# Halved first tiles, high parts first in unit 1, x ahead of W in unit 2, and A0 times A1 in 256-column matmuls

## The diff under test

- The first W tile and the first x tile come as two DMAs each of one chunk, in the order W, x, W, x. ACT and DVE split them chunk by chunk, and PE does the 12 matmuls of chunk 0 and then the 12 of chunk 1.
- Unit 1 now does its 8 matmuls of high times high first, then low W, then low x, where it had waited for both low parts ahead of its first matmul.
- For unit 2, ACT and DVE split x ahead of W.
- The identity matmuls ahead of it are 13 where they were 16.
- The high and low part of A1 lie side by side for each chunk, and A0's high part is multiplied by both in one matmul of 256 columns; A0's low part times A1's high part stays a matmul of 128 columns. So g_mm has four matmuls a time where it had six.
- To stay within the number of semaphores, four of the sums t1 to t4 share one (t_done); their order on DVE is as it was.

```diff
-    lr_w = [sb(f"lr_w{i}", [P, HD], F32R) for i in range(2)]
+    lr_w_all = sb("lr_w", [P, 2 * HD], F32R)
+    lr_w = [lr_w_all[:, i * HD:(i + 1) * HD] for i in range(2)]
+
+    a1_split_in = lr_w_all[:, :].rearrange("p (c s n) -> p c s n", c=HC, s=2)
...
 
         sp.dma_start(ids[:, :, :], shared.ids_in).then_inc(ids_loaded, 16)
 
-        for u in range(4):
+        for c, w_sem, x_sem in ((0, w_half_loaded, x_half_loaded), (1, w_loaded[0], x_loaded[X11][0])):
+            sp.dma_start(w_raw[0][:, c:c + 1, :], unit_of(W[A11], 0)[:, c:c + 1, :]).then_inc(w_sem, 16)
+            sp.dma_start(x_raw[X11][:, c:c + 1, :], xT[0, 0, :, 0, c:c + 1, :]).then_inc(x_sem, 16)
+        for u in range(1, 4):
             if u == 2:
                 sp.wait_ge(w_hi_done, 2)
             if u == 3:
...
@@ -835,7 +864,7 @@
             act.wait_ge(a1_loaded, 16 * NB)
             if kh:
                 act.wait_ge(*unit_end(UNITS - 1))
-            act.copy(lr_w[0][:, :].rearrange("p (c b r) -> p c b r", c=HC, b=NB),
+            act.copy(a1_split_in[:, :, 0, :].rearrange("p c (b r) -> p c b r", b=NB),
                      a1_raw[:, :, kh * HC:(kh + 1) * HC, :].rearrange("p b c r -> p c b r")).then_inc(a1_hi_done, 1)
...
-        for n in range(-1, LAST + 1):
+        act.wait_ge(lo_half, EYE_HALF)
+        act.copy(w_hi[0][:, 0, :], w_raw[0][:, 0, :]).then_inc(hi_half, 1)
+        act.wait_ge(x_half_loaded, 16)
+        act.copy(b_hi[:, 0, :], x_raw[X11][:, 0, :]).then_inc(hi_half, 1)
+        act.wait_ge(presum_done, 1)
+        act.copy(w_hi[0][:, 1, :], w_raw[0][:, 1, :]).then_inc(w_hi_done, 1)
+        act.wait_ge(x_loaded[X11][0], 16)
+        act.copy(b_hi[:, 1, :], x_raw[X11][:, 1, :]).then_inc(x_hi_done, 1)
+
+        for n in range(0, LAST + 1):
...
             due = slot_due(n)
+            if n == 1:
+                x_split(*due)
             if n + 1 < LAST:
                 w_split(n + 1)
-            if due:
+            if due and n != 1:
                 x_split(*due)
...
+        def eye_half(c):
+            dve.wait_ge(*((w_loaded[0], 16) if c else (w_half_loaded, 16)))
+            dve.tensor_tensor(w_raw[0][:, c, c * P:(c + 1) * P], w_raw[0][:, c, c * P:(c + 1) * P], eye[:, :],
+                              ALU.add).then_inc(presum_done if c else lo_half, 1)
+
+        def w_half(c):
+            dve.wait_ge(*((w_hi_done, 1) if c else (hi_half, W_HALF)))
+            dve.tensor_tensor(w_lo[0][:, c, :], w_raw[0][:, c, :], w_hi[0][:, c, :].bitcast(F32), ALU.subtract
+                              ).then_inc(w_ready if c else lo_half, 1)
+
+        def x_half(c):
+            dve.wait_ge(*((x_hi_done, 1) if c else (hi_half, X_HALF)))
+            dve.tensor_tensor(b_lo[:, c, :], x_raw[X11][:, c, :], b_hi[:, c, :].bitcast(F32), ALU.subtract
+                              ).then_inc(x_ready if c else lo_half, 1)
+
...
         dve.wait_ge(eye_done, 2)
-
-        for n in range(-1, LAST + 1):
+        eye_half(0)
+        w_half(0)
+        eye_half(1)
+        x_half(0)
+        w_half(1)
+        x_half(1)
+        w_add(1)
+
+        for n in range(0, LAST + 1):
...
                 due = slot_due(n)
+                if n == 1:
+                    x_split(*due)
                 if n + 1 < LAST:
                     w_split(n + 1)
-                if due:
+                if due and n != 1:
                     x_split(*due)
...
         def g_mm(kh, j):
             pe.wait_ge(a1_ready, kh + 1)
             for c in (2 * j, 2 * j + 1):
-                for k, (a0, a1) in enumerate(((a0_hi, 0), (a0_hi, 1), (a0_lo, 0))):
-                    pe.matmul(j_ps[:, a1 * P:(a1 + 1) * P], a0[:, c, :], lr_w[a1][:, c * P:(c + 1) * P],
-                              start=(kh == 0 and c == 0 and k == 0), stop=(kh == 1 and c == HC - 1 and k > 0),
-                              skip_group_check=True)
-
-        def first_unit():
-
-            pe.wait_ge(w_hi_done, 1)
-            pe.wait_ge(x_hi_done, 1)
+                pe.matmul(j_ps[:, 0:2 * P], a0_hi[:, c, :], a1_split_in[:, c, :, :].rearrange("p s n -> p (s n)"),
+                          start=(kh == 0 and c == 0), stop=(kh == 1 and c == HC - 1), skip_group_check=True)
+                pe.matmul(j_ps[:, 0:P], a0_lo[:, c, :], a1_split_in[:, c, 0, :],
+                          start=False, stop=(kh == 1 and c == HC - 1), skip_group_check=True)
+
+        def first_units():
+
+            for c in range(2):
+                for w, x in ((w_hi, b_hi), (w_lo, b_hi), (w_hi, b_lo)):
+                    if x is b_lo:
+                        pe.wait_ge(*((x_ready, 1) if c else (lo_half, X_LO_HALF)))
+                    elif w is w_lo:
+                        pe.wait_ge(*((w_ready, 1) if c else (lo_half, W_LO_HALF)))
+                    elif c:
+                        pe.wait_ge(w_hi_done, 1)
+                        pe.wait_ge(x_hi_done, 1)
+                    else:
+                        pe.wait_ge(hi_half, X_HALF)
+                    for t in range(4):
+                        pe.matmul(y_ps[t][:, :], w[0][:, c, t * P:(t + 1) * P], x[:, c, :],
+                                  start=(c == 0 and w is w_hi and x is b_hi), stop=False)
+            pe.wait_ge(w_hi_done, 2)
+            pe.wait_ge(x_hi_done, 2)
             for w, x in ((w_hi, b_hi), (w_lo, b_hi), (w_hi, b_lo)):
                 if w is w_lo:
-                    pe.wait_ge(w_ready, 1)
+                    pe.wait_ge(w_ready, 2)
                 if x is b_lo:
-                    pe.wait_ge(x_ready, 1)
+                    pe.wait_ge(x_ready, 2)
                 for t in range(4):
                     for c in range(2):
-                        pe.matmul(y_ps[t][:, :], w[0][:, c, t * P:(t + 1) * P], x[:, c, :],
-                                  start=(c == 0 and w is w_hi and x is b_hi), stop=False)
+                        pe.matmul(y_ps[t][:, :], w[1][:, c, t * P:(t + 1) * P], x[:, 2 + c, :], start=False, stop=False)
 
         def wake():
 
             pe.wait_ge(eye_done, 2)
-            for _ in range(16):
+            for _ in range(13):
                 pe.matmul(j_ps[:, 0:P], eye[:, :], eye[:, :], start=True, stop=True)
 
         wake()
...
             if n == 0:
-                first_unit()
+                first_units()
                 continue
-            pe.wait_ge(w_ready, n + 1)
-            if g == 0:
-                pe.wait_ge(x_ready, 4 * q + j + 1)
-            for t in range(4):
+            if n > 1:
+                pe.wait_ge(w_ready, n + 1)
+                if g == 0:
+                    pe.wait_ge(x_ready, 4 * q + j + 1)
+            for t in range(4) if n > 1 else ():
```

More of the change, by code:

```diff
@@ L87, in unit_of @@
     return block[u // 2, :, u % 2 * 2:u % 2 * 2 + 2, :]
+T3, T2, T4, T1 = range(4)
 def one_level(nc, ctx, own, shared, xT, A0n, B0, W, A1, B1, yT):
@@ L101, in one_level @@
     BANKS, RAWS, STAGES = 5, 4, 4
+    W_HALF, X_HALF = 1, 2
+    EYE_HALF, W_LO_HALF, X_LO_HALF = 1, 2, 3
     def at(n):
@@ L179, in one_level, with t_due @@
     stk_at |= {unit(p, P7, 5): (2 * p + 1, 1) for p in range(PAIRS)}
+    def t_due(n):
+        p, o, u = at(n)
+        due = []
+        if o == (P1 if p else P2) and (1 if p else 3) <= u < (5 if p else 7):
+            due.append((T3, p, u - (1 if p else 3)))
+        if o == P2 and (1 if p else 4) <= u < (5 if p else 8):
+            due.append((T2, p, u - (1 if p else 4)))
+        if o == P6 and 1 <= u < 5:
+            due.append((T4, p, u - 1))
+        if o == P7 and 1 <= u < 5:
+            due.append((T1, p, u - 1))
+        return due
+    t_no = {use: i + 1 for i, use in enumerate(use for n in range(LAST) for use in t_due(n))}
     def slot_due(n):
@@ L322, in one_level @@
     eye_done = shared.eye_done
+    w_half_loaded = sem("w_half_loaded")
+    x_half_loaded = sem("x_half_loaded")
+    hi_half = sem("hi_half")
+    lo_half = sem("lo_half")
     j_base_done = sem("j_base_done")
@@ L333, in one_level @@
     x_ready = sem("x_ready")
[L334 to L337, removed]
+    t_done = sem("t_done")
     unit_done = sem("unit_done")
@@ L813, in x_split @@
             else:
-                act.wait_ge({P6: t2_done, P7: t3_done, P4: t4_done, P5: t1_done}[o], 4 * p + j + 1)
+                act.wait_ge(t_done, t_no[{P6: T2, P7: T3, P4: T4, P5: T1}[o], p, j])
             act.copy(b_hi[:, 2 * j:2 * j + 2, :], x_raw[i][:, 2 * j:2 * j + 2, :]).then_inc(x_hi_done, 1)
@@ L988, in t3 @@
             dve.wait_ge(x_loaded[X22][j], 16 * (p + 2))
-            dve.tensor_tensor(two(X12, j), two(X12, j), two(X22, j), ALU.subtract).then_inc(t3_done, 1)
+            dve.tensor_tensor(two(X12, j), two(X12, j), two(X22, j), ALU.subtract).then_inc(t_done, 1)
         def t2(p, j):
-            dve.wait_ge(t3_done, 4 * p + j + 1)
+            dve.wait_ge(t_done, t_no[T3, p, j])
             dve.wait_ge(x_ready, 4 * (p * PRODUCTS + P1) + j + 1)
-            dve.tensor_tensor(two(X11, j), two(X11, j), two(X12, j), ALU.subtract).then_inc(t2_done, 1)
```

(21 more changed lines are left out.)

## The program it belongs to

```python
# x: (8, 512, 2048); W: (2048, 2048); rank 16
Bx = einsum('bni,bri->bnr', x, L0_B[itok_3_7])
x  = x + einsum('bnr,bor->bno', Bx, L0_A[itok_3_7])
base = einsum('bsi,io->bso', x, W)
xr   = einsum('bsi,bir->bsr', x, lora_A[itok_0_15])
x  = x + base + einsum('bsr,bro->bso', xr, lora_B[itok_0_15])
```

## Baseline

| what | value |
|---|---|
| time, median of 3 runs (lowest to highest) | 1304.33 us (1303.61 to 1306.55) |
| the profiled execution's own time | 1304.33 us |
| its span, first to last instruction | 1302.6 us |
| granted TensorE clock, mean over the span | 1.000 |
| busy share of the span: PE, PEld, DVE, ACT, POOL | 99%, 82%, 73%, 35%, 12% |
| PE's share of the chain that ended last | 90% |
| first W load issued, DVE's identity on it begins | 1.33 us, 5.76 us |
| PE idle ahead of the first matmul of unit 0, waiting for ACT b_hi | 1.4 us |
| PE idle ahead of unit 2, waiting for DVE b_lo | 0.5 us |
| PE's longest total of waits for another engine (second part, DVE stage) | 1.7 us in 2 waits |

### Its profile

How to read it: one execution, slowest core, us unless ns; L and a number is a source line. 1 busy time by engine, 2 the same in 40 slices (tenths; PEclk the granted TensorE clock), 3 DMA queues, 4 the chain that set the end, 5 groups by cost and what they waited for, 6 DMA issues and landing times.

```text
span 1302.6 us, 15500 instructions
## 1 busy us (share of the span) xinstructions
PE 1292.0 (99%) x5716; PEld 1067.7 (82%) x5716; DVE 956.6 (73%) x1031; ACT 458.8 (35%) x540; POOL 161.5 (12%) x277
## 2 busy tenths in 40 slices
PE   8999999999999999999999999999999999999998
PEld 7888888888888888888888888887888888888776
DVE  4447766556785686877677866769898887778998
ACT  3322222222234422332232443334433344444451
POOL 3001120111033210001201100111100110100021
PEclk9999999999999999999999999999999999999999
DMA  8886977668999965668978473572965987868478
GB/s 275 277 291 202 315 256 222 230 218 291 348 392 234 296 219 200 211 224 290 371 241 310 162 259 117 191 254 97 263 226 203 367 263 209 229 168 266 122 194 211
DMA packets 87549, 316.33 MB, mean 243 GB/s; under 512 B 15650, under 2 KB 15650, under 8 KB 81074
## 3 DMA queue, kind: packets, MB, share of 16 engines
q1 hardware_dynamic: 61010, 246.44, 55.0%
q0 software_dynamic: 26464, 68.90, 19.1%
HBM read 213.48 MB, written 102.83 MB: 243 GB/s over the span
## 4 chain that ended last, share of the span: by engine, by line
PE 90%; DVE 5%; DMA 2%; issue 1%; ACT 1%; POOL 0%; DVEq 0%; SPq 0%; ACTq 0%
PE ps L1340 46%; PE ps L2517 34%; PE ps L1289 3%; PE ps L2466 2%; PE ps L1247 2%; DVE xq L2241 1%; PE ps L1268 1%; DMA out_y<-stage 1%; DVE b_lo L2260 1%; PE ps L2452 1%; DMA out_y<-stage_all 1%; DMA lr_more<-lrw 1%; DVE w_lo L2254 0%; PE ps L1312 0%; PE ps L1297 0%
## 5 line engine op out<-in xcount | busy, mean ns | idle before, releaser
L1340 PE MATMUL ps<-b_hi,w_hi 128*128 128x512 f32 x888 | 345.7, 389 | 0.5 <-DVE b_lo L980 0.5
L1340 PE MATMUL ps<-b_hi,w_lo 128*128 128x512 f32 x888 | 345.5, 389 | 0.0
L1340 PE MATMUL ps<-b_lo,w_hi 128*128 128x512 f32 x888 | 345.4, 389 | 0.0
L2517 PE MATMUL ps<-b_hi,w_hi 128*128 128x512 f32 x784 | 257.8, 390 | 1.9 <-DVE stage L2288 1.7
L2517 PE MATMUL ps<-b_lo,w_hi 128*128 128x512 f32 x784 | 259.3, 389 | 0.0
L2517 PE MATMUL ps<-b_hi,w_lo 128*128 128x512 f32 x784 | 257.5, 389 | 0.0
L1340 PEld LDWEIGHTS ps<-b_hi,w_hi 128*128 128x128 f32 x888 | 166.7, 188 | 35.5 <-issue 0.8
L1340 PEld LDWEIGHTS ps<-b_hi,w_lo 128*128 128x128 f32 x888 | 166.7, 188 | 34.7
L1340 PEld LDWEIGHTS ps<-b_lo,w_hi 128*128 128x128 f32 x888 | 166.7, 188 | 34.6
L2087 ACT CAST w_hi<-wq 128x1024 fp32r<-128x1024 f32 x98 | 103.3, 1054 | 209.0 <-PE ps L2517 196.0
L2517 PEld LDWEIGHTS ps<-b_hi,w_hi 128*128 128x128 f32 x784 | 147.0, 188 | 33.9 <-DVE stage L2288 2.9
(11 more groups left out here) (186 smaller groups left out, 1281.1 us busy)
## 6 DMA issues: line engine op xcount, KB each, us to landing
x_raw<-in_xT SPq DMA_DIRECT2D x56, 512.0 KB, 7.2
wq<-w_ops SPq DMA_DIRECT2D x28, 1024.0 KB, 5.5
w_raw<-in_W SPq DMA_DIRECT2D x55, 512.0 KB, 6.5
xq<-in_xT SPq DMA_DIRECT2D x44, 512.0 KB, 6.2
out_y<-stage POOLq DMA_DIRECT2D x38, 512.0 KB, 5.7
w_sum<-x_raw SPq DMA_DIRECT2D x24, 512.0 KB, 8.6
out_y<-stage_all POOLq DMA_DIRECT2D x48, 256.0 KB, 6.9
wq<-w_sum SPq DMA_DIRECT2D x12, 1024.0 KB, 6.9
```

Source lines behind the costliest of these rows:

```text
L1340: last = pe.matmul(bank[:, :], w[n % 2][:, c, t * P:(t + 1) * P], x[:, 2 * j + c, :], start=(j == 0 and c == 0 and w is w_hi and x is b_hi ...
L2517: last = pe.matmul(out, w[:, h, c, col:col + P], b[:, 2 * (q % 2) + c // 2, c % 2, :], start=(po in (Q1, Q2, Q5, Q3) and i == 0), stop=(i ...
```

## Timing with the edit

The edit hardly moved the run time (-0.18%).

The changed kernel takes 1302.23 us (median of 22 runs, 1301.34 to 1305.50) against 1304.76 us for the kernel before in the same calls: 2.53 us less. The ratio is 0.9982, 95% interval [0.9976, 0.9988]. Where PE leads or lags is read more finely from the traces than from these times; the two traces are compared at the same piece of work.

What follows compares the result with a forecast made beforehand. The prediction took PE to bound the kernel almost from end to end, 99% busy and 90% of the chain. Start 1.8, unit 2 0.5 and A0 times A1 1.8 sum to 4.1 us, giving 1300.3 us, range 1298.6 to 1303.0 us.

Steps and rivals of the forecast that it cites:

- the start: Start of PE's stream: half tiles let the first matmul begin near 6.5 us; gain capped at about 1.7 to 1.8 us.
- A0 times A1: Eight places: four matmuls take 0.47 us where six took 0.70 us, giving back 0.23 us each, 1.8 us in all.
- The step that failed: Behind the first matmul: unit 1 follows without a gap, and PE arrives at A0's matmuls near 17.5 us.
- x ahead of W: Ahead of unit 2: b_lo is made before W's low part, out of PE's way, saving 0.5 us more.
- a late x as a danger: Rival in the loads: shifted order delays A0 or x, eating all gain and 3 us more, 1307.3 us; slower got 0.04.
- PE's arrival at the A0 matmuls: After unit 1: PE used to arrive at 19.6 us and would now arrive near 17.5 us.
- the cast of half a tile: At the first tiles: it takes half as long as a full cast, which is 1.04 us.
- A0's load as the cap: After unit 1: A0's cast waits for its DMA until 16.86 us, capping the gain at about 1.7 to 1.8 us.
- The rival that matmuls of 256 columns would take twice as long as thought: In A0 times A1: 256-column matmuls take twice as long, leaving only the start's gain; no chance of its own given.
- All of it at the end: Later units: their loads have slack, so the whole 4.1 us gain should remain at the end.

## Looking back

### Why the forecast of the time held and its sum did not

The forecast was 1300.3 us, 1298.6 to 1303.0 us, from a sum of 4.1 us; measured were 1302.23 us, 2.53 us less than before, which is inside that range and 1.9 us slower than its likeliest value. The direction and the parts that gain were right, the size of the start was not: forecast at 2.3 us together with unit 2, it measured 1.15 us in one trace of the changed kernel and 0.62 us in another. That the time still fell inside the range owes something to the width of the range and nothing to this step.

**Main cause of the measured gain.** PE is the bound nearly throughout, and two things shortened its stream, the larger of them A0 times A1. A0 times A1 in four matmuls instead of six takes 0.40 us instead of 0.62 us in each of eight units: with only this part of the change PE was 1.59 us further ahead behind the eighth unit than at unit 2. That form took 1302.53 us against 1304.17 us, 1.6 us less in the median, with an interval that just reaches no change. The start brought unit 2 forward from 24.58 to 23.43 us in one trace and to 23.96 us in another. Together PE was 2.73 and 2.33 us ahead behind the eighth unit, and the time fell by 2.53 us (in a second, smaller set of runs 1303.42 against 1304.78 us, 1.4 us less). With A0 times A1 put back and only the start changed PE led by 0.81 us there, but the time (1304.11 against 1304.17 us) does not show it, so the start's part rests on the traces.

**The start, forecast at 1.8 us, and 0.5 us more at unit 2.** The first matmul was forecast near 6.5 us and came at 6.68 us. The step that failed is the one behind it: that unit 1 would follow without a gap and that PE would stand ready for the A0 matmuls near 17.5 us. PE waited 0.56 us (0.97 us in a second profiled execution of the same kernel, the second trace below) for x of unit 1, which came later because the first tiles were halved. With halved loads 1.69 to 1.77 MB were moved from 2 to 9 us in four traces, with whole ones 2.11 to 2.18 MB in four, at much the same busy share of the queue of SyncE's loads (81 to 83% against 83 to 89%). I had counted what half a load brings sooner and not what halving costs the loads behind it. With the first tiles loaded whole and everything else of the change kept, the first matmul came 0.56 us later, but unit 1 began without a gap and unit 2 at 22.79 us, 1.79 us sooner than before.

So the gain at the start needs no halved loads: with whole ones 1.17 us are won up to the first A0 matmul, by splitting and multiplying by chunks and by unit 1 taking high parts first, which no run separates, and 0.62 us by x ahead of W. Against that trace the halved loads took 0.6 and 1.2 us back. In the second trace of the changed kernel the first A0 matmul began at 19.43 us, just as before, so there x ahead of W was all that was left of the start. The forecast had named a late x as a danger, at a price of all the gain and 3 us more; it came true at a price of 0.6 to 1.2 us. Two smaller terms were off as well: PE's arrival at the A0 matmuls before was put at 19.6 us and is 19.43 us in the trace, and the cast of half a tile takes 0.62 us and not half of 1.04 us.

The Trainium skill, in "Perfetto Trace Analysis", section "DMA Optimizations", holds both sides of this: batching small transfers into larger ones, 2 KB into 4 KB or 8 KB for instance, can improve throughput, and splitting may let some work start sooner where the DMA engines are generally idle. Taken for the rows of a tile, which are 2 KB for half a tile here and 4 KB for a whole one, that makes the halves a poor bet, and the traces agree: SyncE's queue was 85% busy from 2 to 9 us in the kernel before, and with halves a byte took 13% more of the queue's packet time, W's first chunk was used 0.98 us sooner, and x of unit 1 was cast 0.7 to 1.6 us later.

Whether it is the packets of half a row or the two more issues that delay x is shown only in part. The first x tile speaks against the issues: whole, it was issued at 1.75 us and cast from 6.6 us, behind a wait of 0.22 us; its second half alone was issued at 2.68 us, 0.93 us later, and cast at 8.57 to 9.21 us in four traces, 2.0 to 2.7 us later. That it shared the queue with the loads of unit 1 may have delayed it too. With whole tiles and the loads of unit 1 issued 0.6 us later, x of unit 1 was still cast without a wait at 10.67 us; the changed kernel issues them another 0.3 to 0.4 us later, which was not tried.

**A0's load as the cap.** It was said that A0's first low part, near 17.7 us, would cap the gain. In the first trace of the changed kernel it came at about 18.45 us, together with PE, and held PE a little: from the first matmul of unit 1 to the second one on A0 it was 5.90 us, against 5.75 us in the second trace. In the second A0 was cast at 14.96 us and PE came at 19.43 us, late from unit 1. It is a larger gate only where PE is faster: it cost some 0.25 us in the run with whole tiles and later issues. Its time of arrival varied from 14.96 to 17.63 us under halved loads, and why is open.

**x ahead of W.** Forecast at 0.5 us, and about right. From the first A0 matmul to unit 2 PE needs 5.15 us in the kernel before and in the changed kernel with W put first again, and 4.53 us where x is ahead and nothing else holds it: 0.62 us. In the first trace of the changed kernel it was 4.88 us, so only 0.27 us were won there: the load of the adapter stack held ACT until 19.32 us (17.71 us in the kernel before), x was cast behind the stack, and w_lo was done only at 23.38 us (22.16 + 1.22). Of the 0.35 us lost against 4.53 us, 0.11 us are the late low part of A0, as the first A0 matmul was followed by the second after 0.34 us and not 0.23 us.

**A0 times A1, forecast at 0.23 us eight times, 1.8 us.** Measured 0.20 us eight times, 1.6 us. The reason given was that the weight load sets the pace, 0.12 us for each matmul however narrow. The traces agree with it: in both kernels the weight loads of this part begin 0.11 us apart, and a matmul takes 0.10 us on the mean, six of 128 columns (0.62 us) as well as two of 256 and two of 128 (0.40 us); no run changes the weight loads alone. The size was a little high, since 0.12 us counted in what the six cost the matmuls behind them (1.44 us where 1.36 us are usual), and that cost stays behind the four (1.45 us). The rival that matmuls of 256 columns would take twice as long as thought did not occur.

**All of it at the end.** Nearly: a lead of 2.73 us at 120.37 us was 2.39 us at 1196.53 us, and the whole span was 2.9 us shorter. PE's wait for a DVE sum ahead of the later A0 matmuls grew from 0.2 us before to 0.4 us, and to 0.7 us in the second trace.

### What to carry to other kernels

Splitting a first load so that work can begin sooner has a price for everything queued behind it; count the bytes that the queue moves until the second and third tile are due, not only when the first half lands. In this kernel splitting the computation alone, on a tile loaded whole, brought unit 2 forward further (to 22.79 us) than with the load halved too (23.43 and 23.96 us). A head start passes through a gate that hangs on PE itself and stops at one that hangs on a load, so for each wait behind the start ask which of the two it is; and an operand that needs nothing from PE should be made ready ahead of one that does.

### What the runs showed that was not expected

- The identity matmuls ahead of unit 0 ran at a varying pace: in the kernel before 32 (the 16 of the code show as two each) took 5.43 us, and in its form with A0 times A1 changed 6.75 us; the 26 of the changed kernel took 5.38 us. The granted clock reads 1.00 in all these microseconds. In the second trace of the changed kernel b_hi was cast by 6.24 us and the first matmul began at 7.08 us, with no wait shown for another engine, so the identity matmuls ahead of it probably held it; it cost nothing, since unit 1 waited later.
- The times of one kernel spread over some 4 to 5 us (before: 1303.4 to 1308.5 us). From the run of 24 matmuls near 1197 us to the end of the span, six of the eight traces taken of these kernels took 103.1 to 104.2 us; the other two (A0 times A1 alone and the start alone, whose profiled executions took 1305.47 and 1305.69 us) took 106.6 and 105.6 us, with one wait of 1.5 and 1.3 us in the second part that the others lack. A spread of this size hides changes of one microsecond from the times, not from the milestones in a trace.
